# A message-passing kernel: edges given to partitions in whole runs and loaded straight from the inputs, with orders that count GpSimd's first gathers

## What was changed

Each partition now holds NE = 196 consecutive edges, four of them in each chunk, so a chunk takes four edges from each of 128 places of the sorted list. Edge arrays come straight from the inputs, one run per partition; GpSimd's iota and VectorE's memsets prepare the padding, and index arrays are padded with the first edges' values. The padded DRAM copies are gone, the index tile is split in two, and the edge attributes have a tile of their own. `Plan` starts GpSimd at the end of the stage's first gathers (5 streams x pairs x FETCH, FETCH = 2600 ns). The tables of times of five stages are replaced; that of the final stage stays. Elsewhere `k.gidx` becomes `k.gsrc` or `k.gdst`.

```diff
@@ -20,6 +20,9 @@
 RD = max(RDS)
 EP = NCH * CH
 PAD = EP - E
+NE = NCH * T
+LASTS = E - (P - 1) * NE
+assert 0 < LASTS <= NE
 
-KS, KD, EW, DISD, INVD, INVS, SKS, SKD, EA = 0, 4, 8, 12, 16, 20, 24, 28, 32
-RF = 40
+KS, KD, EW, DISD, INVD, INVS, SKS, SKD = 0, 4, 8, 12, 16, 20, 24, 28
+RF = 32
...
 VECTOR, SCALAR, TENSOR, GPSIMD, SYNC = "vector", "scalar", "tensor", "gpsimd", "sync"
 TIMES = {
-    "gcn": (89831, 75029, (
-        (-642729, -3705, 53579, -70067, 10376, -157267, 6812, -92646, -82522, 68693, 80909, -126615, 23245, 261576,
...
-         97965, 106869, -60754, 238307),
+    "gcn": (99632, 78961, (
+        (37964, 38801, 39915, 22622, 42692, 32727, 41811, 47838, 357589, 101051, 50963, -422910, 66850, 52415, 58706,
...
@@ -287,9 +288,10 @@
 
 class Plan:
     def __init__(self, streams, begun, many, period, when, carried):
-        lines = []
+        lines, first = [], 0
         for s, nodes in enumerate(streams):
             pairs = sum(1 for n in nodes if n.name.startswith("fetch"))
+            first += pairs * FETCH
...
         self.order, self.prior = [], {}
-        free = {VECTOR: 0, SCALAR: 0, TENSOR: 0, GPSIMD: 0, SYNC: 0}
+        free = {VECTOR: 0, SCALAR: 0, TENSOR: 0, GPSIMD: first, SYNC: 0}
         held, chain = {}, {}
...
@@ -541,13 +543,7 @@
         self.node = dram("node", (R, WT), F32)
         self.sums = dram("sums", (R, 2 * D), F32)
         self.small = dram("small", (NT, 2), F32)
-        self.src = dram("src_keys", (EP,), I32)
-        self.dst = dram("dst_keys", (EP,), I32)
         self.key_rows = dram("key_rows", (2, NCH * T, P), F32)
-        self.gsrc = dram("src_rows", (EP,), I32)
-        self.gdst = dram("dst_rows", (EP,), I32)
-        self.ew = dram("ew_padded", (EP,), F32)
-        self.ea = dram("ea_padded", (EP, 2), F32)
...
         self.gamma = sb("gamma", [P, D], F32)
         self.beta = sb("beta", [P, D], F32)
         self.mask = sb("mask", [P, U, HALF], BF16)
-        self.gidx = sb("gidx", [P, NCH, 2 * T], I32)
+        self.gsrc = sb("gsrc", [P, NCH, T], I32)
+        self.gdst = sb("gdst", [P, NCH, T], I32)
+        self.ea = sb("ea", [P, NCH, 2 * T], F32)
         self.rec = sb("rec", [P, NCH, RF], F32)
...
@@ -692,11 +687,25 @@
         LINKS = 11
         RECS = 6
 
+        def load_edges(eng, to, of, each, signal, again=False):
+
+
+            eng.dma_start(to[0:P - 1], of[0:(P - 1) * each].rearrange("(p n) -> p n", n=each)).then_inc(signal, 16)
+            eng.dma_start(to[P - 1:P, 0:LASTS * each // NE], of[(P - 1) * each:].unsqueeze(0)).then_inc(signal, 16)
+            if again:
+                eng.dma_start(to[P - 1:P, LASTS:NE], of[0:PAD].unsqueeze(0)).then_inc(signal, 16)
+
+        gs, gd = k.gsrc.rearrange("p c t -> p (c t)"), k.gdst.rearrange("p c t -> p (c t)")
+        ks, kd = (keyI[:, n, :, :].rearrange("p c t -> p (c t)") for n in range(2))
+        we = ewt.rearrange("p c t -> p (c t)")
+        ea = k.ea.rearrange("p c t -> p (c t)")
+
         @block.gpsimd
         def _(pool):
             pace = Pace(set_off)
-            nc.gpsimd.memset(zero[:, :], 0.0).then_inc(zero_set, 1)
-            nc.gpsimd.iota(padkey[:, :], pattern=[[1, PAD]], base=N, channel_multiplier=0).then_inc(zero_set, 1)
+            for n in range(2):
+                nc.gpsimd.iota(keyI[:, n, :, :], pattern=[[T, NCH], [1, T]], base=N - LASTS,
+                               channel_multiplier=0).then_inc(keys_blank, 1)
             nc.gpsimd.memset(rec[:, :, :], 0.0).then_inc(rec_zero, 1)
             nc.gpsimd.memset(k.zero[:, :], 0.0).then_inc(zero_set, 1)
             nc.gpsimd.memset(k.ident[:, :], 0.0).then_inc(memzero, 1)
@@ -722,21 +731,20 @@
                                                fill=1.0, base=u * P, pattern=[[-1, HALF]], channel_multiplier=1)
             last.then_inc(const_set, 1)
 
-            pool.wait_ge(index_in, 32)
+            pool.wait_ge(src_in, 48)
             for n in range(NCH):
                 i, c = n // G, n % G
                 if i > 0:
                     pool.wait_ge(kept[c], i * 16)
-                tiles(lambda t: gather(pool, pace, xs[c][:, t, :], inp["x"], gidx[:, i * G + c, t:t + 1], gathered[c]))
+                tiles(lambda t: gather(pool, pace, xs[c][:, t, :], inp["x"], k.gsrc[:, i * G + c, t:t + 1], gathered[c]))
         @block.sync
         def _(sp):
-            sp.wait_ge(padded, 16 * 10)
-            sp.dma_start(gidx[:, :, 0:T], tb.gsrc.rearrange("(c p t) -> p c t", p=P, t=T)).then_inc(index_in, 16)
-            sp.dma_start(gidx[:, :, T:2 * T], tb.gdst.rearrange("(c p t) -> p c t", p=P, t=T)).then_inc(index_in, 16)
-            sp.dma_start(ewt[:, :, :], tb.ew.rearrange("(c p t) -> p c t", p=P, t=T)).then_inc(ew_in, 16)
-            sp.wait_ge(rec_zero, 1)
-            sp.dma_start(rec[:, :, EA:EA + 2 * T], tb.ea.rearrange("(c p t) k -> p c (t k)", p=P, t=T)).then_inc(rec_in, 16)
+            load_edges(sp, gs, inp["src"], NE, src_in, True)
+            load_edges(sp, gd, inp["dst"], NE, dst_in, True)
+            sp.wait_ge(blank, 2)
+            load_edges(sp, we, inp["edge_weight"], NE, ew_in)
+            load_edges(sp, ea, inp["edge_attr_2"].rearrange("e k -> (e k)"), 2 * NE, ea_in)
...
         @block.scalar
         def _(act):
-            act.dma_start(tb.src[0:E], inp["src"]).then_inc(padded, 16)
-            act.dma_start(tb.dst[0:E], inp["dst"]).then_inc(padded, 16)
-            act.dma_start(tb.gsrc[0:E], inp["src"]).then_inc(padded, 16)
-            act.dma_start(tb.gdst[0:E], inp["dst"]).then_inc(padded, 16)
-            for to, name in ((tb.gsrc, "src"), (tb.gdst, "dst")):
-                act.dma_start(to[E:EP].unsqueeze(1), inp[name][E - 1:E].partition_broadcast(PAD)).then_inc(padded, 16)
-            act.dma_start(tb.ew[0:E], inp["edge_weight"]).then_inc(padded, 16)
-            act.dma_start(tb.ea[0:E, :], inp["edge_attr_2"]).then_inc(padded, 16)
-            act.wait_ge(zero_set, 2)
-            act.dma_start(tb.src[E:EP].unsqueeze(0), padkey[:, :]).then_inc(pads_out, 16)
-            act.dma_start(tb.dst[E:EP].unsqueeze(0), padkey[:, :]).then_inc(pads_out, 16)
-            act.dma_start(tb.ew[E:EP].unsqueeze(0), zero[:, 0:PAD]).then_inc(padded, 16)
-            act.dma_start(tb.ea[E:EP, :].rearrange("e k -> (e k)").unsqueeze(0), zero[:, 0:2 * PAD]).then_inc(padded, 16)
-            act.wait_ge(pads_out, 32)
-            act.wait_ge(padded, 16 * 10)
-            act.dma_start(keyI[:, 0, :, :], tb.src.rearrange("(c p t) -> p c t", p=P, t=T)).then_inc(edges_in, 16)
-            act.dma_start(keyI[:, 1, :, :], tb.dst.rearrange("(c p t) -> p c t", p=P, t=T)).then_inc(edges_in, 16)
+            act.wait_ge(keys_blank, 2)
+            load_edges(act, ks, inp["src"], NE, edges_in)
+            load_edges(act, kd, inp["dst"], NE, edges_in)
             for n, name in enumerate(("L1_gnn_W1_l", "L1_gnn_W1_r", "L1_gnn_W2_l", "L1_gnn_W2_r",
                                       "L3_gnn_W_self", "L3_gnn_W_neighbor")):
                 act.dma_start(wraw[:, n, :], inp[name]).then_inc(weights_in, 16)
...
-            dve.wait_ge(edges_in, 32)
+            nc.vector.memset(ewt[:, :, :], 0.0).then_inc(blank, 1)
+            nc.vector.memset(k.ea[:, :, :], 0.0).then_inc(blank, 1)
+            dve.wait_ge(edges_in, 64)
             link(nc.vector.tensor_copy(keyF[:, :, :], keyI[:, :, :, :].rearrange("p n c t -> p n (c t)")))
...
             dve.wait_ge(rec_zero, 1)
-            dve.wait_ge(ew_in, 16)
+            dve.wait_ge(ew_in, 32)
...
@@ -1336,7 +1333,7 @@
 
             def pair(n, i, c):
                 for t in (2 * n % T, 2 * n % T + 1):
-                    at_dst = k.gidx[:, i * G + c, T + t:T + t + 1]
+                    at_dst = k.gdst[:, i * G + c, t:t + 1]
```

More of the change, by code:

```diff
@@ L53 @@
 TIMES = {
-    "gcn": (89831, 75029, (
[39 rows of a table removed]
-    )),
[33 rows of a table removed]
-    )),
[26 rows of a table removed]
-    )),
-    "mlp": (91203, 79811, (
[39 rows of a table removed]
-    )),
-    "mean": (66129, 64668, (
[30 rows of a table removed]
+    "gcn": (99632, 78961, (
[37 rows of a table added]
+    )),
[32 rows of a table added]
+    )),
[26 rows of a table added]
+    )),
+    "mlp": (92043, 77167, (
[40 rows of a table added]
+    )),
+    "mean": (68133, 64681, (
[30 rows of a table added]
     )),
@@ L639, in sem @@
             return ctx.enter_context(nc.semaphore(name))
-        NE = NCH * T
-        zero = sb("zero", [1, 2 * PAD], F32)
-        padkey = sb("padkey", [1, PAD], I32)
         wraw = sb("wraw", [P, 6, D], F32)
@@ L650, in setup_phase @@
         keyI = sb("keyI", [P, 2, NCH, T], I32)
-        gidx, rec = k.gidx, k.rec
+        rec = k.rec
         ewt = sb("ewt", [P, NCH, T], F32)
@@ L678, in setup_phase @@
         zero_set, const_set, memzero = sem("zero_set"), sem("const_set"), sem("memzero")
-        padded, index_in, edges_in, weights_in = sem("padded"), sem("index_in"), sem("edges_in"), sem("weights_in")
```

(26 more changed lines are left out.)

## The program it belongs to

```python
def reference(x, src, dst, edge_attr_2, edge_weight, ...):
    h = relu(ln(x))                                   # layer 0: GCN
    deg = segsum(ones, src); dis = where(deg > 0, deg ** -0.5, 0)
    w = where(src == dst, 0, dis[src] * edge_weight * dis[dst])
    x = x + segsum(w[:, None] * h[dst], src) + (dis * dis)[:, None] * h
    h = relu(ln(x))                                   # layer 1: two SAGE convolutions
    for Wl, Wr, b in (first, second):
        h = relu(segsum(h[src], dst) / max(indeg, 1) @ Wl.T + b + h @ Wr.T)
    x = x + h
    h = relu(ln(x))                                   # layer 2: edge MLP, node update
    msg = relu([h[src], h[dst], edge_attr_2] @ mW1 + mb1) @ mW2 + mb2
    agg = segsum(msg, dst) / max(indeg, 1)
    upd = relu([h, agg] @ uW1 + ub1) @ uW2 + ub2 + h
    x = x + ln(upd) * gamma + beta
    h = relu(ln(x))                                   # layer 3: mean of neighbours
    mean = segsum(h[dst], src) / max(count, 1)
    return x + relu(h @ W_self.T + b_self + where(count > 0, mean @ W_neighbor.T + b_neighbor, 0))
```

## The kernel as it stood

| what | value |
|---|---|
| time, median of 3 runs | 5089.7 us (5080.91 to 5090.17) |
| profiled execution, its own time / its span | 5076.97 us / 5075.2 us |
| busy share of the span: PE, DVE, ACT, POOL | 74%, 81%, 72%, 75% |
| setup, up to the first gather of the gcn stage | 320.3 us |
| transfers | 864.37 MB, mean 170 GB/s |

### One profiled run, no edit

How to read it: one execution, slowest core, us unless ns; L and a number is a source line. 1 busy time by engine, 2 the same in 40 slices (tenths; PEclk the granted TensorE clock), 3 DMA queues, 4 the chain that set the end, 5 groups by cost and what they waited for, 6 DMA issues and landing times. The chain is left out here.

```text
span 5075.2 us, 85268 instructions
## 1 busy us (share of the span) xinstructions
PE 3742.7 (74%) x21822; PEld 2959.3 (58%) x22135; DVE 4104.3 (81%) x20424; ACT 3645.4 (72%) x9165; POOL 3786.5 (75%) x3164
## 2 busy tenths in 40 slices
PE   5617787778677777888868888888788885665655
PEld 4416666666555666677755656666566664554544
DVE  7729999999899997778878888888799996665654
ACT  0028888889777787678778888888787885765654
POOL 6767787875677776888767777777577886777777
PEclk9858999999788989999989999999998997877776
DMA  9966777776666666676659989887566664333332
GB/s 236 322 199 194 203 202 200 201 197 171 165 148 151 157 146 149 153 159 153 147 134 269 252 222 255 239 233 208 131 142 143 149 141 84 103 92 96 97 98 70
DMA packets 875159, 864.37 MB, mean 170 GB/s; under 512 B 127746, under 2 KB 658564, under 8 KB 874598
## 3 DMA queue, kind: packets, MB, share of 16 engines
q1 hardware_dynamic: 536752, 566.02, 35.0%
q0 software_dynamic: 219520, 231.60, 26.6%
q10 hardware_dynamic: 118392, 61.27, 4.7%
HBM read 339.86 MB, written 524.22 MB: 170 GB/s over the span
## 5 line engine op out<-in xcount | busy, mean ns | idle before, releaser
L1241 POOL DMA_INDIRECT node<-sage_comb,leadd x392 | 632.5, 1614 | 193.8 <-DMA node<-sage_comb,leadd 101.4
L472 PE MATMUL dense_p<-ident,dense_h 128*128 128x128 f32 x1956 | 338.0, 301 | 371.1 <-ACT dense_h L466 361.1
L466 ACT ACTIVATE dense_h<-dense_x,dense_n_shift,dense_n_rstd 128x128 f32<-128x128 f32 x1304 | 534.7, 486 | 75.2 <-DVE dense_n_shift L455 74.7
L472 PEld LDWEIGHTS dense_p<-ident,dense_h 128*128 128x128 f32 x1956 | 238.5, 152 | 469.8 <-ACT dense_h L466 445.2
L1241 POOL DMA_INDIRECT sums<-mlp_same,leadh x196 | 321.8, 1642 | 139.4 <-issue 73.9
L482 PE MATMUL dense_p<-wT,dense_hT 128*128 128x128 f32 x2608 | 371.1, 289 | 48.7 <-ACT dense_hT L1076 20.8
L1241 POOL DMA_INDIRECT node<-gcn_comb,leads x196 | 320.0, 1632 | 114.8 <-issue 60.3
L1241 POOL DMA_INDIRECT sums<-mean_comb,leads x196 | 323.0, 1648 | 89.0 <-DMA sums<-mean_comb,leads 43.9
L482 PEld LDWEIGHTS dense_p<-wT,dense_hT 128*128 128x128 f32 x2608 | 374.0, 207 | 21.5 <-issue 6.4
L1076 ACT ACTIVATE dense_hT<-dense_p 128x512 f32<-128x512 f32 x489 | 285.5, 588 | 43.3 <-PE dense_p L472 41.7
L472 PE MATMUL final_p<-ident,final_h 128*128 128x128 f32 x588 | 123.8, 353 | 242.2 <-ACT final_h L466 241.8
(11 more groups left out here) (321 smaller groups left out, 13816.9 us busy)
## 6 DMA issues: line engine op xcount, KB each, us to landing
node<-b SPq DMA_DIRECT2D x392, 256.0 KB
sums<-zero_row SPq DMA_DIRECT2D x392, 256.0 KB
node<-zero_row ACTq DMA_DIRECT2D x49, 1152.0 KB
dense_x<-in_x SPq DMA_DIRECT2D x163, 256.0 KB
out<-dense_y SPq DMA_DIRECT2D x163, 256.0 KB
x_src<-xs SPq DMA_DIRECT2D x49, 256.0 KB, 6.0
y_dst<-gcn_y SPq DMA_DIRECT2D x49, 256.0 KB, 3.2
sage_xs<-x_src SPq DMA_DIRECT2D x49, 256.0 KB
```

The costliest lines, as they stand in the source:

```text
L466: tiles(lambda t: nc.scalar.activation(out[:, t, :], x[:, t, :], func, bias=b.sh[:, t:t + 1], scale=b.rs[:, t:t + 1])).then_inc(done, 1)
L472: return tiles(lambda t: nc.tensor.transpose(ps[:, t * P:(t + 1) * P], x[:, t, :], ident))
L1241: pool.indirect_dma_start(table, bass.IndirectOffsetOnAxis(ap=leads[:, i * G + c, t:t + 1], axis=0), e.comb[c][:, t, :], None, element_off ...
```

## Measured

Change in run time: -0.19%.

| | before | after |
|---|---|---|
| median of 20 runs each, us | 5088.85 (5079.91 to 5103.76) | 5081.34 (5070.17 to 5091.38) |
| ratio | | 0.9981 (95% interval 0.9973 to 0.9990) |
| profiled execution, its own time / its span, us | 5076.97 / 5075.2 | 5089.15 / 5087.2 |

The change is worth 7.5 us, 0.19%, where 43 us were forecast. The two profiled executions stand the other way round: that of before is quicker than all 20 runs beside it, that of after is among the slowest of its own. So stages are compared over several traces, and the time by the medians.

A forecast was written before the change was run, and what follows sets the result against it. It took the kernel up to the first layer as bound by transfers; setup 23, VectorE's wait 12 and later stages with new orders 8 made 43 us, from 5090 to 5047 us, between 5000 and 5078.

The forecast's parts named there:

- the setup: Phase up to the first layer: removing padded copies and 16-byte loads ends it 23 us earlier, the lesser of two moves.
- the gathers: GpSimd's 196 setup gathers: index load lands by about 8 us instead of waiting on DRAM, so they move up 23 us.
- the zero fills: Node table fills on ScalarE's queue: start near 18 us after some 30 short issues, 24 us earlier, at some 330 GB/s.
- the two ends: End of setup: fills end near 299 us, gathers only some four microseconds earlier, at 295 us.
- VectorE's wait at the start of the gcn stage: First layer: VectorE loses 35.9 us waiting for gathered degrees; the order now counts those gathers, credited 12 us.
- Later stages and new orders: Later stages: counting the first gathers there too, plus the new orders, gains 8 us together, with either sign.
- The prediction's counter-case: All six stages: orders for GpSimd's late start keep VectorE or GpSimd waiting 12 us each, 72 us, ending near 5119 us.

## Looking back

### Why the prediction was wrong

**Main cause: the setup gave 5.4 us in the traces, not the 23 us forecast.** That is 18 of the 35 us that are missing; the other 17 are the later stages' (below). The prediction moved the gathers up by 23 us and the zero fills by 24 us and took the lesser as the gain. In the trace ScalarE was through with the fills 15.8 us earlier, and the last gather came 11.4 us later.

*Where the setup ends.* The prediction took the two ends as level, four microseconds apart. They have different tails. In all nine traces (the two kernels and seven variants) the gcn stage starts at the later of two times: some 9.3 us after the last gather is issued, or 20.9 us after ScalarE has issued the last fill, since in its program the square roots of the degrees stand behind the fills, and VectorE's two reciprocals (10.2 us) and a store come after the roots. The kernel before (timeline):

```profile
61.06 1.03 POOL L627 DMA_INDIRECT xs<-in_x,gidx  x1 [0.30 <-DMA xs<-in_x,gidx]
...
62.39 1.01 POOL L627 DMA_INDIRECT xs<-in_x,gidx  x1 [0.30 <-DMA xs<-in_x,gidx]
...
299.36 1.28 ACT L804 ACT_TABLE_LOAD   x1 [299.36 <-issue]
...
320.28 0.95 POOL L627 DMA_INDIRECT gcn_x<-in_x,gidx  x1 [0.16 <-issue]
```

There the fills set the end (299.4 + 20.9), and the gathers, the last at 294.2 us, had 17 us to spare: up to 17 us could have been had by the fills alone. In the change ScalarE is through at 283.6 us, which alone would let the gcn stage start at 304.5 us; the gathers (305.6 + 9.3) hold it until 314.9 us.

*The fills.* They were to start near 18 us after "some 30 short issues"; the first was issued at 34.9 us (42.2 before). The issues were not short: those of the second key array, a load of 127 partitions of 784 bytes and one of the last partition, held ScalarE's queue for 4.87 and 9.56 us, and those of the weights behind them took 17.4 us. While the loads of 127 rows ran alone the chip moved 20 to 24 GB/s, where the same setup later moves some 320; from 3 to 9 us their packets took 7.0% of the time of 16 DMA engines, about that of one engine. By 45 us the change had moved 5.7 MB (31, 121 and 227 GB/s over 15 us each), the kernel before 2.9 MB (47, 26 and 119): 2.8 MB, 8 to 9 us at the limit, where the forecast implied 24 us of it. Issuing each load of 127 rows as 112 and 15 rows, with the gathers kept quick, put the edge keys in SBUF at 6.2 us (26.8 in the change), the first fill at 16.8 us and the gcn stage at 293.8 us, 26.5 us earlier than before, and the kernel took 0.9946 of the time before (0.9925 to 0.9968). The Trainium skill has a rule for it ("DMA: Bandwidth & Descriptors", "Why a DMA increments its semaphore by 16 and not by 1"): a transfer runs on the largest number of engines up to 16 that divides the slowest dimension of both its sides, so 127 rows get one engine and 112 get 16. The rates here agree with that; which engines worked no view here shows.

*The gathers.* They started at 9.9 us, 21.6 us earlier, but the last came at 305.6 us, 11.4 us later than before. Beside VectorE's one-hot instructions, in pairs of 0.43 us, a gather settled at 1.72 us, four pairs, for 91 gathers; the trace of before had 100 at 1.33 us, about three pairs, and 1.25 us once VectorE was idle. Those 0.39 us times 91 are 35 us. A wait of 6.9 us for a buffer came on top; the store that frees it stood on SyncE's queue behind the edge loads until 30.9 us. On the other side 20 gathers that ran at 1.72 us in the trace of before ran at 1.25 us here, which gave back 9 us. From the first to the last the gathers took 295.7 us, against 262.7 us before. With VectorE made to wait for three more gathers before each chunk, and nothing else, the gathers ended at 277 us. Undoing one cause alone moved little, as the other limit then ends the setup: gcn stage at 312.3 us with quick gathers, at 308.9 us with quick loads, at 293.8 us with both, against 314.9 us. The forecast left the gathers' length as one trace had it: the setup of the kernel before, run again with only the later orders changed, had 1.72 us and lasted 331 us. Against that pace the setup gained 16 us and not 5. With the new loads alone, though, the kernel took as long as before (0.9989 to 1.0012), which has room for a setup shorter by 5 or 6 us and a final stage longer by 4, and hardly for one shorter by 16.

**VectorE's wait at the start of the gcn stage: right in size.** 12 us were credited, a third of the 35.9 us that VectorE lost there waiting for the gathered degrees. The wait fell to 12.0 us, and the stage takes 947 us in the mean of the seven traces with the new orders, 958 us in the two with the old: 11 us. How much of them comes of this wait, and how much of the stage's other new orders, no run separates.

**Later stages and new orders: forecast 8 us gained, with either sign; measured some 9 us lost.** By the same means the new orders gain 4.5 us in sage1 and 2.4 us in sage2, and lose 2.3 us in mlp and 9.5 us in mean, 5 us lost in all; the mlp figure is within the spread of the old orders' two traces (994 and 1006 us). The new edge layout adds 4 us to the final stage (773 us in seven traces, 769 us in the two with the old layout); each of the 392 write issues there is some 13 ns longer, 5 us in all. Why the mean stage lost was not tried and stays open. All orders together, on the old setup, were worth 0.12%, some 6 us (-0.25% to +0.01%).

**The sum.** Setup -5, gcn stage -11, the later stages +9: -7, where the medians say -7.5. That they agree so well is partly luck, since the setup's -5 is the difference of two single executions. The prediction's counter-case (each stage 12 us longer) did not come; only the mean stage lost nearly that much. The measured 5081 us lie just above the stated range of 5000 to 5078 us. The step that failed is the setup's term, which took the new loads for short ones and the gathers' length as given.

### What to carry to other kernels

When small loads are re-laid, look at how many rows each takes, and at what waits behind them on the issuing queue: one row count (127) held up 58 MB of fills by 18 us. When a phase ends by two limits, write down what still follows each of them (here 9.3 and 20.9 us) before taking them as level; moving one alone gave 2.6 or 6.0 us here, and both together 21.1 us. A pace read from one trace, where two engines get in each other's way, needs a second trace before it goes into a sum.

### What the runs showed of the hardware

- GpSimd's gathers settled at three paces with the same instructions: 1.25 us with VectorE idle, 1.33 us or 1.72 us beside its one-hot instructions (1.78 us when these were made longer). Where VectorE was not made to wait, one pace held for 90 to 100 gathers, through most of the one-hot work. It changed beside that work in one trace only: before, a gap of 2.9 us between two gathers came between 1.33 us and 1.72 us.
- The Trainium skill ("SBUF — State Buffer", "SBUF: two separate sides") says that VectorE and GpSimd share one port pair, which a GpSimd instruction, or a VectorE instruction in a two-port mode, holds for its whole length. Gathers in steps of whole VectorE pairs (1.72 us to 0.43 us, 1.78 us to 0.445 us) agree with it; whether these instructions ran in such a mode no view shows, and what chooses between three and four pairs stays open.
- While fills and gathers run together, transfers in the setup stay at some 315 to 335 GB/s at a DMA share of 1.1.
- Loads of 127 rows of 784 bytes moved at 20 to 24 GB/s, and the next issues on the same queues took up to 10.7 us each. With 112 and 15 rows the loads of the second key array were issued in 1.1 us.
- Five fills issued at 16.7 us behind loads of 127 rows left the transfers at 184 and 241 GB/s in the next 30 us, below that level, and the gcn stage started 4 us later than without this.
